# Flamingo-style block with a per-head Toeplitz convolution: term sums on GpSimd, pair products on VectorE, one PSUM bank per transpose direction

### Which function is being tuned?

```python
def _L0_xattn_ref(k, v, q, ssm_kernel, D, head_dim):
    kv = jnp.einsum('bhil,bhjl->bijhl', k_, v_)         # here k = v = ctx
    y = irfft(rfft(kv, n=2 * L) * rfft(ssm_kernel, n=2 * L), n=2 * L)[..., :L]
    out = y + kv * D[None, None, None, :, None]
    out = jnp.einsum('bijhl,bhil->bjhl', out, q_)       # q = layernorm(x)
    ...
x = x + tanh(g_xattn[0]) * _L0_xattn_ref(ctx, ctx, _layernorm(x), ssm_kernel, D, 8)
x = x + tanh(g_ffn[0]) * _L0_ffn_ref(_layernorm(x), ...)  # routed GELU network, top 256 of each 512 tokens (not touched by the change)
```

### What was edited?

The four multiplications of a quarter stay on VectorE, but now fill half of a prod buffer that holds two quarters. The reduction over eight terms becomes four additions for each half head on GpSimd (64 to 32 to 16 to 8 values), in place and then into qT. The pair products move from GpSimd to VectorE; their slid operand cx, which ScalarE lays, now lies in two PSUM banks, and the other operand is read from ctxT directly. They are made two heads ahead, after the third and the fourth quarter of a head. To make room in PSUM, the transposes of each direction have one bank in place of two; TensorE turns four tiles at a time, at two places of each head, and ScalarE moves them out in between. The diff, cut: left out are helpers' arguments, initial counts of semaphores and the lines that only rename.

```diff
-        cx = [sb(f"cx{k}", [P, HLB, WRAP], F32) for k in range(2)]
         qx = [sb(f"qx{k}", [P, LB, WRAP], F32) for k in range(2)]
-        prod = [sb(f"prod{k}", [P, QLB, HD * HD], F32) for k in range(2)]
+        prod = [sb(f"prod{k}", [P, HLB, HD * HD], F32) for k in range(2)]
         toep = [sb(f"toep{k}", [P, 2, L], F16) for k in range(2)]
...
-        t_ps = [pb(f"t_ps{k}", [P, 4, P]) for k in range(2)]
-        f_ps = [pb(f"f_ps{k}", [P, 4, P]) for k in range(2)]
+        cx_ps = [pb(f"cx_ps{k}", [P, 512]) for k in range(2)]
+        cx = [t[:, 0:HLB * WRAP].rearrange("p (a w) -> p a w", w=WRAP) for t in cx_ps]
+        t_ps = pb("t_ps", [P, 4, P])
+        f_ps = pb("f_ps", [P, 4, P])
 
         ctx_in, x_in, fx_in, x1_out = sem("ctx_in"), sem("x_in"), sem("fx_in"), sem("x1_out")
         passed = sem("passed")
...
 
+            def low(n, k, half):
+                if half == 0:
+                    pool.wait_ge(y_done, C_DONE + NL * n - NL)
+                pool.wait_ge(kvh_ready, 2 * n + half + 1)
+                a = slice(half * HALF, (half + 1) * HALF)
+                G.tensor_tensor(kvl[k][:, a], kv[half][:], kvh[k][:, a], ALU.subtract).then_inc(kvl_ready, 1)
+
+            def sums(n, half, par, col):
+
+                b = prod[half]
+                pool.wait_ge(terms_made, C_TERMS + 4 * n + 2 * half + 2)
+                G.tensor_tensor(b[:, :, 0:32], b[:, :, 0:32], b[:, :, 32:64], ALU.add).then_inc(sum_step, 1)
+                pool.wait_ge(sum_step, 4 * n + 2 * half + 1)
+                G.tensor_tensor(b[:, :, 0:16], b[:, :, 0:16], b[:, :, 16:32], ALU.add).then_inc(sum_step, 1)
+                pool.wait_ge(sum_step, 4 * n + 2 * half + 2)
+                pairs = b[:].rearrange("p (r e b) w -> p r e b w", r=2, e=2)
+                for e in range(2):
+                    lt = 2 * half + HALF * e
+                    ins = G.tensor_tensor(qT[par][:, lt:lt + 2, :, bass.ds(col, HD)], pairs[:, :, e, :, 0:HD],
+                                          pairs[:, :, e, :, HD:2 * HD], ALU.add)
+                ins.then_inc(out_ready, 1)
+
+            def begin():
+                low(0, 0, 0)
+                low(0, 0, 1)
+
             def step(s, par, u, fin, prep, more):
                 for k in range(2):
                     n = s * GR + 2 * u + k
-
-                    def products(half):
-                        pool.wait_ge(cx_ready, 2 * n + half + 1)
-                        pool.wait_ge(kvl_ready, C_LOW + 2 * n + half - 1)
-                        dst = kv[half][:].rearrange("p a b r -> p (a b) r")
-                        both = [P, HLB, FULL, HD]
-                        G.tensor_tensor(dst[:, :, 0:FULL * HD].rearrange("p a (d i) -> p a d i", d=FULL),
-                                        cx[half][:, :, 0:HD].rearrange("p a (d i) -> p a d i", d=1).broadcast_to(both),
-                                        slide(cx[half], both), ALU.mult)
-                        G.tensor_tensor(dst[:, :, FULL * HD:PAIRS], cx[half][:, :, 0:FULL], cx[half][:, :, FULL:HD],
-                                        ALU.mult).then_inc(kv_ready, 1)
-
-                    def low(half):
-                        pool.wait_ge(kvh_ready, 2 * n + half + 1)
-                        a = slice(half * HALF, (half + 1) * HALF)
-                        G.tensor_tensor(kvl[k][:, a], kv[half][:], kvh[k][:, a], ALU.subtract).then_inc(kvl_ready, 1)
-
-                    products(0)
-                    products(1)
-                    pool.wait_ge(y_done, C_DONE + NL * n - NL)
-                    low(0)
-                    low(1)
+                    if more or k == 0:
+                        low(n + 1, 1 - k, 0)
+                        low(n + 1, 1 - k, 1)
+                    sums(n, 0, par, (2 * u + k) * HD)
+                    sums(n, 1, par, (2 * u + k) * HD)
 
             pool.sem_inc(kvl_ready, C_LOW)
-            pool.sem_inc(kv_ready, C_KV)
-            stages(pool, step, None, None)
+            pool.sem_inc(out_ready, C_OUT)
+            stages(pool, step, None, None, begin)
 
         @block.scalar
         def _(act):
...
 
-                first = ((n // GR) % 2) * (LB * P) + (n % GR) * HD
                 for half in range(2):
                     act.wait_ge(kv_ready, C_KV + 2 * n + half - 1)
-                    src = [bass.AP(ctxT_all[:].tensor, first + half * HLB * P, [[2 * LB * P, P], [P, HLB], [1, w]])
-                           for w in (HD, WRAP - HD)]
-                    A.activation(cx[half][:, :, 0:HD], src[0], ACT.Copy)
-                    A.activation(cx[half][:, :, HD:WRAP], src[1], ACT.Copy).then_inc(cx_ready, 1)
+                    A.activation(cx[half][:, :, 0:HD], ctx_of(n, half, [[1, HD]]), ACT.Copy)
+                    A.activation(cx[half][:, :, HD:WRAP], ctx_of(n, half, [[1, WRAP - HD]]), ACT.Copy).then_inc(cx_ready, 1)
 
...
                         high(n + 1, 1 - k, 1)
+                    if prep:
+                        if k == 1 and fin:
+                            act.wait_ge(staged_ready, (s - 1) * UP + u + 1)
+                        turn(s + 1, 1 - par, u, [2 * k])
                     if k == 0 and fin:
                         stage_out(s, par, u)
                     if prep:
-                        if k == 1 and fin:
-                            act.wait_ge(staged_ready, (s - 1) * UP + u + 1)
-                        turn(s + 1, 1 - par, u, range(2 * k, 2 * k + 2))
+                        turn(s + 1, 1 - par, u, [2 * k + 1])
                     if more:
...
 
                 if r == 0:
                     dve.wait_ge(qx_ready, n + 1)
-                dve.wait_ge(out_ready, C_OUT + Q - 1)
+                if r % 2 == 0:
+                    dve.wait_ge(out_ready, C_OUT + 2 * n + r // 2 - 1)
                 dve.wait_ge(y_done, C_DONE + NL * n + 2 * r + 2)
...
 
-                dve.wait_ge(terms_made, C_TERMS + Q + 1)
-                o = qT[par][:, r:NL:HALF]
-                V.tensor_reduce(o[:, :, :, bass.ds(col, HD)], t[:].rearrange("p a (t j) -> p a j t", j=HD), AX_X,
-                                ALU.add).then_inc(out_ready, 1)
+            def products(n, half):
+
+                dve.wait_ge(cx_ready, 2 * n + half + 1)
+                dve.wait_ge(kvl_ready, C_LOW + 2 * n + half - 1)
+                dst = kv[half][:].rearrange("p a b r -> p (a b) r")
+                both = [P, HLB, FULL, HD]
+                V.tensor_tensor(dst[:, :, 0:FULL * HD].rearrange("p a (d i) -> p a d i", d=FULL),
+                                slide(cx[half], both), ctx_of(n, half, [[0, FULL], [1, HD]]), ALU.mult)
+                V.tensor_tensor(dst[:, :, FULL * HD:PAIRS], cx[half][:, :, FULL:HD], ctx_of(n, half, [[1, FULL]]),
+                                ALU.mult).then_inc(kv_ready, 1)
 
             ch = Chain(dve, prep_step)
...
-                    return V.scalar_tensor_tensor(row[:, a], f_ps[g][:].rearrange("p a b -> p (a b)"),
+                    dve.wait_ge(back, C_BACK + 2 * n + g + 1)
+                    return V.scalar_tensor_tensor(row[:, a], f_ps[:].rearrange("p a b -> p (a b)"),
                                                   coef[:, bass.ds((s - 1) % 3, 1), bass.ds(u, 1)].rearrange("p a b -> p (a b)"),
                                                   row[:, a], ALU.mult, ALU.add)
 
                 def first():
                     dve.wait_ge(x1_ready, 1 + n)
                     dve.wait_ge(fx_in, 16 * n + 16)
-                    dve.wait_ge(back, C_BACK + 2 * n + 2)
-                    bank(0)
+                    bank(0).then_inc(f_moved, 1)
 
                 def second():
-                    bank(1).then_inc(x1_ready, 1)
+                    bank(1).then_inc(f_moved, 1)
+                    dve.wait_ge(f_moved, C_FMOVED + 2 * n + 2)
+                    dve.sem_inc(x1_ready, 1)
 
                 return first, second
...
-                for k in range(2):
+                fin_first, fin_second = ([g] for g in finish_steps(s, u)) if fin else (none, none)
+                beside = [[none, c[0:1], list(c[1:4]) + list(fin_first)], [none, list(x) + list(fin_second), f]]
+                for k in range(2):
+                    n = s * GR + 2 * u + k
                     for r in range(4):
-                        quarter(s * GR + 2 * u + k, k, r, par, (2 * u + k) * HD)
-                        for small in beside[k][r]:
+                        quarter(n, k, r, par, (2 * u + k) * HD)
+                        if more and r >= 2:
+                            products(n + 2, r - 2)
+                        for small in beside[k][r] if r < 3 else none:
                             small()
+
...
                         pe.wait_ge((cs_ready, q_ready)[g // 2], n + 2)
-                    pe.wait_ge(turned_moved, C_MOVED + 4 * n + g - 1)
+                    pe.wait_ge(turned_moved, C_MOVED + 4 * n + g)
                     for a in range(4):
                         lt = (g % 2) * 4 + a
 
```

(75 more changed lines are left out.)

### Where does the old version spend its time?

The page is one execution under the profiler, slowest core; times in us unless marked ns, Lnnn a source line. Parts: engine busy times, 40 slices in busy tenths (PEclk is TensorE's granted clock), DMA queues, the critical chain, the costliest instruction groups (busy, mean ns, idle before and its releaser), DMA issues.

```text
span 5313.5 us, 83241 instructions
## 1 busy us (share of the span) xinstructions
PE 4808.2 (90%) x28032; PEld 3889.1 (73%) x28032; DVE 3658.7 (69%) x6140; ACT 1894.4 (36%) x3008; POOL 1342.5 (25%) x930
## 2 busy tenths in 40 slices
PE   4888888888888888935999999999999999999997
PEld 3666666666666667734888888888888888888886
DVE  5999999999999999954645545556455455464443
ACT  4333433334334333313333333333333333333321
POOL 2555555555555555610000000000000000000000
PEclk9999999999999999967999999999999999999998
DMA  3223333323323332245435536454355354543432
GB/s 102 61 68 94 88 90 86 92 87 90 87 91 90 87 87 83 70 152 166 115 127 159 147 110 148 143 159 115 127 161 145 113 145 143 159 115 127 127 95 52
DMA packets 416502, 598.01 MB, mean 113 GB/s; under 512 B 24208, under 2 KB 287376, under 8 KB 416336
## 3 DMA queue, kind: packets, MB, share of 16 engines
q1 hardware_dynamic: 385264, 478.27, 32.1%
q0 software_dynamic: 31072, 117.48, 7.4%
HBM read 511.46 MB, written 84.22 MB: 112 GB/s over the span
## 4 chain that ended last, share of the span: by engine, by line
PE 53%; DMA 1%; DVE 1%; ACT 0%; issue 0%; POOL 0%; DVEq 0%; SPq 0%; POOLq 0%; ACTq 0%
PE h_ps L1208 26%; PE o_ps L1217 26%; PE xt_ps L1194 1%; DMA out_dram<-x1t,put_row 0%; DMA br_all<-in_L_ffn_b_r_dram 0%; DMA wall<-w_col 0%; DVE x1t L1096 0%; DMA x1t<-x,get_row 0%; DVE junk L1023 0%; DVE rst L1010 0%; ACT hf L979 0%; DMA w_row<-wall 0%; DVE rst L1011 0%; ACT x1t L952 0%; ACT hh L982 0%
## 5 line engine op out<-in xcount | busy, mean ns | idle before, releaser
L692 PE MATMUL y_ps<-kvh,toep 128*128 128x288 f16 x9216 | 1808.3, 292 | 279.4 <-DVE prod L516 264.9
L692 PE MATMUL y_ps<-kvl,toep 128*128 128x288 f16 x4608 | 1345.9, 292 | 0.0
L692 PEld LDWEIGHTS y_ps<-kvh,toep 128*128 128x128 f16 x9216 | 919.6, 100 | 576.5 <-DVE prod L516 321.6
L522 DVE TENSOR_REDUCE qT<-prod 128x1024 f32 (+1 forms) x512 | 1035.3, 2022 | 74.3 <-DVE prod L516 9.3
L1208 PE MATMUL h_ps<-xTh,w1h 128*128 128x512 f32 x2048 | 799.3, 390 | 1.6 <-DVE xTl L1101 1.6
L1217 PE MATMUL o_ps<-w2h,hh 128*128 128x512 f32 x2048 | 800.5, 391 | 0.0
L1208 PE MATMUL h_ps<-xTh,w1l 128*128 128x512 f32 x2048 | 797.5, 389 | 0.0
L1217 PE MATMUL o_ps<-w2h,hl 128*128 128x512 f32 x2048 | 797.3, 389 | 0.0
L1208 PE MATMUL h_ps<-xTl,w1h 128*128 128x512 f32 x2048 | 797.2, 389 | 0.0
L1217 PE MATMUL o_ps<-w2l,hh 128*128 128x512 f32 x2048 | 797.0, 389 | 0.0
L1154 DVE TENSOR_TENSOR acc<-acc,o_ps 128x512 f32<-128x512 f32 x512 | 345.9, 685 | 566.5 <-PE o_ps L1217 566.5
(11 more groups left out here) (134 smaller groups left out, 4933.6 us busy)
## 6 DMA issues: line engine op xcount, KB each, us to landing
w1r<-in_L_ffn_W_dram SPq DMA_DIRECT2D x257, 512.0 KB, 7.1
w2r<-in_L_ffn_W_dram SPq DMA_DIRECT2D x257, 512.0 KB, 6.0
toep<-kpad SPq DMA_DIRECT2D x256, 256.0 KB, 4.0
x_row<-in_x_dram SPq DMA_DIRECT2D x66, 512.0 KB, 3.3
c_row<-in_ctx_dram SPq DMA_DIRECT2D x65, 512.0 KB, 5.1
f_row<-in_x_dram SPq DMA_DIRECT2D x65, 512.0 KB, 5.3
out_dram<-x1t POOLq DMA_DIRECT2D x16, 2048.0 KB, 8.1
x<-f_row SPq DMA_DIRECT2D x60, 512.0 KB, 4.4
```

What stands on the lines that cost most here:

```text
L522: V.tensor_reduce(o[:, :, :, bass.ds(col, HD)], t[:].rearrange("p a (t j) -> p a j t", j=HD), AX_X, ALU.add).then_inc(out_ready, 1)
L692: ins = T.matmul(y_ps[:, at % YB, :, 0:PAIRS], toep[k][:, tp, d], kvp[k][:, mt], start=(mt == 0 and q == 0), stop=(mt == lt and q == 2))
```

### What were the times without the change?

| what | value |
|---|---|
| time, median of 3 | 5315.33 us |
| time of the profiled execution | 5315.0 us |
| its span in the profile | 5313.5 us |
| busy PE / DVE / ACT / POOL | 4808.2 / 3658.7 / 1894.4 / 1342.5 us |
| share of the span | 90% / 69% / 36% / 25% |
| granted TensorE clock, mean of the core | 0.971 of full speed |

### What was expected?

TensorE, no longer VectorE, was taken to set the convolution's pace, near 30.8 us a step. 5315 - 235 (56 steps) - 18 (last eight) + 8 (outside the loop) = 5070 us, range 5015 to 5160 us.

### What happened to the run time?

Change in run time: -6.3%.

The kernel after took 4978.95 us (median of 4 runs, 4974.02 to 4980.66), the kernel before 5315.4 us beside it: a ratio of 0.9365, 95% interval 0.9349 to 0.9381. It is 336 us faster.

A forecast was written before the change was run, and what follows sets the result against it.

The forecast's parts named there:

- The rows turned before and after the loop: Transposes outside the convolution's loop: they lose the overlap of their two transpose banks, about 8 us.
- The way to the other side: In the convolution, GpSimd's strided additions at twice their prices: about 42 us a step, kernel near 5750 us; slower: chance 0.05.

### Why the time fell below the predicted range

The main cause of the gain: the eight-term sums left VectorE, whose load had set the pace of the convolution, so TensorE no longer waits for it. TensorE's waits for VectorE fell from 264.6 us to 3.6 us, and with them went 126 us at half clock, worth some 61 us, and about 28 us of ends of interrupted matmul runs. Of the 336 us gained, the convolution's loop brought 352 us and the first rows gave 17 us back. With both moves of work taken back and the rest of the change kept the kernel took 5345 us, a little more than the kernel before.

Point by point (a step is two heads; there are 64, and 56 of them also prepare a row block for the next stage):

- VectorE was said to set the pace and to fall to about 23 us of a step, once the reductions of 16.2 us go and products of at most 6.5 us come. Right: it is busy for 22.3 us. With only the reductions put back on VectorE the kernel took 5674 us in place of 4979.
- GpSimd, with the sums in place of the products, was said to be busy for 25.5 to 27 us of a step and to stay below TensorE. It did stay below, but with little to spare: 27.2 us, just over that range, against TensorE's 29.05. The 1024-element addition took 2.36 us, where the product's 1.92 us had been taken for it.
- TensorE was then said to set the pace at 30.4 us a step, plus 0.4 us of waits at the single transpose bank. That TensorE sets the pace was right; the size, the 30.8 us, is the step that failed. The 30.4 us were the old step less its waits, taken as a fixed amount of work. But they held the price of the waits: the half clock lost some 61 us over 64 steps, about 1 us a step, and the ends of interrupted matmul runs some 28 us, 0.4 us a step. Without the waits a step took 29.05 us. A stretch of the kernel before at clock 1.00 had already shown TensorE busy for 29.28 us, and that was the row to build on. The 0.4 us of new waits didn't come: TensorE had no idle time between 200 and 1800 us. Together this is 1.75 us a step, 98 us over the 56 steps that prepare a row block, where the whole forecast missed by 91 us (5070 against 4979).
- That long gaps bring the half clock without a heavy load on VectorE was shown with VectorE's light load kept. When TensorE was made to wait 3.7 us in each head it ran 553 us at half clock and the kernel took 5694 us; waits of 1.3 us a head left the clock full and the kernel took 5161 us. The Trainium skill, in "TensorE: Matmul & The Clock Gate", section "What's actually happening", says that "the default state is throttled, and activity releases the throttle"; the traces agree: 0.50 was granted at 37 of the 70 gaps of 2.1 to 3.0 us in the kernel before and at most of the forced waits of some 3.7 us, and 1.00 again after some microseconds of work. Why only about half of the gaps near 3 us did it stays open.
- The rows turned before and after the loop were said to lose about 8 us. Too low at the start: the first rows took 17.2 us longer. TensorE waited 13.5 us there for ScalarE to move the last tiles out of the single bank, waits that the kernel before doesn't have. At the end 3.9 us were gained.
- The way to the other side, GpSimd's additions at twice their price beside a busy VectorE, did not come. It may have been nearer than its 5% chance suggests: what the forecast didn't name is that the operand laid in PSUM keeps it off. With one of the two product operands moved back to SBUF the kernel took 5149 us, 170 us more. VectorE's 128-element product went from 0.28 to 2.43 us and GpSimd's 1024-element addition from 2.36 to some 3.3 us where they overlapped. The Trainium skill, in "SBUF — State Buffer", section "Who interferes with whom", says that a VectorE instruction with two SBUF inputs contends with a GpSimd instruction that reads SBUF, as an exclusive lock; the traces agree, each engine standing until the other's instruction ended.

Open: what the sums' move brings with the pair products left on GpSimd. That kernel doesn't fit: its second buffer for the slid operand needs 1408 bytes of SBUF a partition, and 1216 are left. By the measured durations GpSimd would need 4.8 + 9.1 + 4.8 = 18.7 us a head against TensorE's 14.5 us, which is argued, not shown. For the same lack of room the slid operands of both products can't lie in SBUF at once, so what PSUM is worth for both is not shown.

### What carries over to other kernels?

When a change removes an engine's waits, price its new pace from a stretch of the old trace at full clock and without waits, and not from the old period less the idle time: here that difference was 1.35 us of 30.4. A stretch with a few short waits at full clock came close (29.28 us). When work goes to GpSimd beside a busy VectorE, look at where VectorE's two inputs lie: having one of them in PSUM was worth 170 us for one of the two products here. And ask how long the waits are, since a wait of 1.3 us a head cost its own length and little more, and one of 3.7 us about half as much again (252 us on top of 464).

### What did the runs show of the hardware that was not expected?

A VectorE multiplication of 128 elements took 2430 ns behind a running GpSimd addition when both its inputs lay in SBUF, nine times its 278 ns with one input in PSUM; all 101 such instructions between 200 and 1800 us lay between 2421 and 2441 ns. In-place additions on GpSimd took 2.36 us for 1024 elements and 1.28 us for 512; the broadcast product of 1024 elements took 1.92 us there. Forced gaps of TensorE of up to 1.9 us left the clock at 1.00 in all 126 cases; 126 gaps of 3.7 us on average came with 111 stretches at 0.50 of about 5 us each; and of 70 gaps of 2.1 to 3.0 us in the kernel before about half (37) did, as did 38 of 82 gaps of about 2.04 us in the kernel with only the reductions back on VectorE.
